# Flamingo block on one core: logits interleaved with feed-forward products instead of transposes, and a new slot order on every engine

### What does this kernel compute?

```python
# 64 batches: x [256, 256], ctx [77, 256], mask [256, 77]; all float32, mask int32
def norm(x): return (x - mean(x)) / sqrt(var(x) + 1e-5)
q = norm(x) @ W.T + b
p = softmax(q @ ctx.T + (1 - mask) * -1e9)
x = x + tanh(g_xattn) * (p @ ctx)
x = x + tanh(g_ffn) * (norm(x) @ sign(w_ffn).T)
```

### What was edited?

TensorE begins a slot with the logits of batch t, alternating with the x1_hi products of batch t - 3 (before: t - 2, at the slot's end). The x1_lo products, the xs transpose, the x1 transposes, the half fold and the attention product follow, and the probabilities of batch t are transposed at the end of the same slot. VectorE begins with x1_lo of t - 3, then x1 of t - 2, and then reduces the logits of t. ScalarE runs both exponentials, then x_t, m_sb, x1_hi, ffn_scaled and p_t, and scales only the first half of the rows of xs; GpSimd scales the second half. GpSimd takes both norms in one addition and one power. The gate of the attention is a scale of p_t, so the product c1 is gone. Stores go out a slot later, and the pipeline has one slot more. Ahead of the loop, ScalarE asks for an exponential at once, the sum of the weights' rows and the eviction of the first two x_t are split between ScalarE and VectorE, the first fold uses two PSUM banks, and the preparation of the feed-forward weights is spread over the slots 0 to 2.

The core of the diff, in the order GpSimd, ScalarE, VectorE, TensorE. Removed lines, which are in the kernel above, are mostly left out.

```diff
+            def scale_last(n):
+                j = T - 1
+                pool.tensor_scalar(xs[:, n % R, j], x_in[:, n % N, j], rstd[:, norm1_at(n), 0, j:j + 1],
+                                   shift1[:, n % R, j:j + 1], ALU.mult, ALU.add).then_inc(xs1_done, 1)
...
+                kinds = slice(0 if exists(t0, r + 3) else 1, 2 if exists(t0, r - 3) else 1)
                 if exists(t0, r + 1):
                     pool.wait_ge(mask_loaded[(r + 1) % N // 2], landed(t0, r + 1))
                     at_least(pool, logits_done, t)
...
+                if exists(t0, r + 3):
+                    pool.wait_ge(stats1_done, t + 4)
+                if exists(t0, r - 3):
+                    pool.wait_ge(stats2_done, t - 2)
+                if kinds.start < kinds.stop:
+                    add_eps(i, kinds)
                 if exists(t0, r + 1):
                     negmask(r + 1)
...
+                if kinds.start < kinds.stop:
+                    power(i, kinds, t + 4)
+                    pool.wait_ge(rstd_done, t + 4)
+                if exists(t0, r - 3):
+                    pool.tensor_tensor(c2[:, (r - 3) % R], rstd[:, i, 1], gate_ffn[:], ALU.mult).then_inc(c2_done, 1)
+                if exists(t0, r + 3):
+                    shift(r + 3, t + 4)
+                if exists(t0, r - 4):
+                    pool.wait_ge(ffn_scaled_done, t - 3)
+                    if exists(t0, r - 8):
+                        pool.wait_ge(y_stored[i], landed(t0, r - 8, R))
+                if exists(t0, r + 3):
+                    pool.wait_ge(shift1_done, t + 4)
+                    at_least(pool, xt_psum, t)
+                if exists(t0, r - 4):
+                    pool.tensor_tensor(y[:, i, T - 1], ffn_scaled[:, r % 2], x1[:, i, T - 1],
+                                       ALU.add).then_inc(y_last_done, 1)
+                if exists(t0, r + 3):
+                    scale_last(r + 3)
...
+            def transposed_half(n):
+                act.wait_ge(xt_psum, n + 1)
+                act.activation(x_t[:, n, 0], xt_ps[:, 0], ACT.Copy).then_inc(xt_done, 1)
...
+            act.activation(first_exp[:], one[:], ACT.Exp)
...
+                begins = isinstance(t, int) and t == 0
+                if begins:
+                    transposed_half(1)
+                if exists(t0, r):
+                    act.wait_ge(logits_done, t + 1)
+                    at_least(act, pt_psum, t - 1)
+                    for j in range(T):
+                        ins = act.activation(prob[:, r % 2, j], neg_l[:, r % 2, j], ACT.Exp, scale=-1.0,
+                                             bias=neg_max[:, r % R, j:j + 1],
+                                             accum_out=prob_sum[:, r % R, j:j + 1])
+                    ins.then_inc(exp_done, 1)
                 if r % 2 == 0 and exists(t0, r + 2) and not squares(t0, r + 2):
...
+                    keys_step((r // 2 + 1) % 2, t // 2 + 2 if t < 4 else 4)
+                if begins:
+                    act.wait_ge(gates_loaded, 2 * DMA)
+                    act.activation(g_tanh[:], g_raw[:], ACT.Tanh).then_inc(tanh_ready, 1)
+                if exists(t0, r + 1) and not begins:
+                    act.wait_ge(xt_psum, t + 2)
+                    at_least(act, l_psum, t)
+                    act.activation(x_t[:, (r + 1) % 2], xt_ps[:], ACT.Copy).then_inc(xt_done, 1)
+                if r % 2 == 0 and exists(t0, r + 2):
+                    m_step(0, (r // 2 + 1) % 2, t + 3)
+                if r % 2 == 1 and exists(t0, r + 1):
+                    m_step(1, (r // 2 + 1) % 2, t + 3)
+                if exists(t0, r - 2):
+                    act.wait_ge(x1t_psum, t - 1)
+                    at_least(act, ffn_psum, t - 3)
+                    act.activation(x1_hi[:, r % 2], x1t_ps[:], ACT.Copy).then_inc(hi_done, 1)
+                if isinstance(t, int) and t == 2:
+                    act.wait_ge(wft_psum, 1)
+                    for i in range(C):
+                        ins = act.activation(wf_t[:, i], ffn_ps[i][:, 0:D], ACT.Copy)
+                    ins.then_inc(wft_ready, 1)
                 if exists(t0, r - 3):
                     act.wait_ge(c2_done, t - 2)
                     act.wait_ge(ffn_psum, t - 2)
                     at_least(act, y_last_done, t - 4)
                     act.activation(ffn_scaled[:, (r - 3) % 2], ffn_ps[T - 1][:, 0:D], ACT.Copy,
                                    scale=c2[:, (r - 3) % R, T - 1:T]).then_inc(ffn_scaled_done, 1)
...
+                if begins:
+                    scale_rows(0, 2)
+                    act.wait_ge(tanh_ready, 1)
                 if exists(t0, r):
...
+                    act.wait_ge(pt_psum, t + 1)
+                    at_least(act, pv_psum, t - 1)
+                    act.activation(p_t[:, r % 2], pt_ps[0:K, 0:S], ACT.Copy,
+                                   scale=g_tanh[0:K, 0:1]).then_inc(pt_done, 1)
                 if exists(t0, r + 3):
...
+                    scale_rows(t0, r + 3)
...
+                if exists(t0, r - 3):
+                    dve.wait_ge(hi_done, t - 2)
+                    dve.tensor_tensor(x1_lo[:, (r - 3) % 2], x1t_ps[:], x1_hi[:, (r - 3) % 2].bitcast(F32),
+                                      ALU.subtract).then_inc(lo_done, 1)
                 if exists(t0, r - 2):
...
+                    i = (r - 2) % R
+                    dve.wait_ge(pv_psum, t - 1)
+                    dve.wait_ge(recip_done, t - 1)
+                    at_least(dve, y_last_done, t - 5)
+                    for j in range(T):
+                        ins = dve.scalar_tensor_tensor(out=x1[:, i, j], in0=pv_ps[:, j],
+                                                       scalar=recip[:, i, j:j + 1],
+                                                       in1=x_in[:, (r - 2) % N, j],
+                                                       op0=ALU.mult, op1=ALU.add)
+                    ins.then_inc(x1_done, 1)
+                if exists(t0, r):
+                    dve.wait_ge(l_psum, t + 1)
+                    dve.wait_ge(negmask_done, t + 1)
                 if exists(t0, r - 1):
                     dve.wait_ge(exp_done, t)
                     dve.reciprocal(recip[:, (r - 1) % R], prob_sum[:, (r - 1) % R]).then_inc(recip_done, 1)
+                if exists(t0, r):
+                    for j in range(T):
+                        ins = dve.tensor_tensor_reduce(out=neg_l[:, r % 2, j],
+                                                       in0=l_ps[:, j * K:(j + 1) * K],
+                                                       in1=neg_mask[:, r % 2, j], scale=1.0, scalar=3.0e38,
+                                                       op0=ALU.add, op1=ALU.min,
+                                                       accum_out=neg_max[:, r % R, j:j + 1])
+                    ins.then_inc(logits_done, 1)
+                if isinstance(t, int) and t == 0:
+                    transposed_half(1)
+                    stats1(0, 3)
+                    signs_step[0] = signs()
+                if isinstance(t, int) and t == 1:
+                    dve.wait_ge(prep_step, signs_step[0])
+                    centred_signs()
+                if exists(t0, r - 2):
+                    i = (r - 2) % R
+                    dve.wait_ge(x1_done, t - 1)
+                    at_least(dve, ve_done, t + 1)
+                    moments(x1, i, norm2_at(r - 2), 1, stats2_done)
                 if exists(t0, r - 3):
                     i = (r - 3) % R
                     dve.wait_ge(ffn_psum, t - 2)
...
                                                        scalar=c2[:, i, j:j + 1], in1=x1[:, i, j],
                                                        op0=ALU.mult, op1=ALU.add)
                     ins.then_inc(y_done, 1)
...
                 if exists(t0, r + 4):
...
+                    stats1(t0, r + 4)
...
+            m_step(1, 0, 2, 2, pt_ps)
+            transpose_halves(0)
+            warm_up(2)
...
+                    if isinstance(t, int) and t < 2:
+                        pe.wait_ge(xt_half_done, t + 1)
                     if r % 2 == 0:
                         pe.wait_ge(m_done, t + 2)
                     at_least(pe, logits_done, t)
+                for j in range(T):
+                    for c in range(C):
+                        if exists(t0, r):
+                            ins = pe.matmul(l_ps[:, j * K:(j + 1) * K], x_t[:, r % 2, c, j * P:(j + 1) * P],
+                                            m_sb[:, c, r % R], start=(c == 0), stop=(c == C - 1))
+                            if (j, c) == (T - 1, C - 1):
+                                ins.then_inc(l_psum, 1)
+                        if exists(t0, r - 3):
+                            if (j, c) == (0, 0):
+                                pe.wait_ge(hi_done, t - 2)
+                                at_least(pe, y_done, t - 3)
+                                if isinstance(t, int) and t == 3:
+                                    pe.wait_ge(wft_ready, 1)
```

(140 more changed lines are left out.)

294 lines of the change are left out of this document (96 added, 198 removed).

### What does the profiler show before the change?

How to read it: one execution, slowest core, us unless ns; L and a number is a source line. 1 busy time by engine, 2 the same in 40 slices (tenths; PEclk the granted TensorE clock), 3 DMA queues, 4 the chain that set the end, 5 groups by cost and what they waited for, 6 DMA issues and landing times.

```text
span 284.2 us, 9372 instructions
## 1 busy us (share of the span) xinstructions
PE 272.5 (96%) x2222; PEld 261.9 (92%) x2222; DVE 247.9 (87%) x815; ACT 244.8 (86%) x709; POOL 214.2 (75%) x585
## 2 busy tenths in 40 slices
PE   7689999999999999999999999999999999999982
PEld 6678999999999999999999999999999999999961
DVE  3678999999999999999999999999999999998882
ACT  1588999999999999999999999999999999999642
POOL 2546878887888788888878888888788878885543
PEclk9999999999999999999999999999999999999999
DMA  6906778798877788788878777877778878841212
GB/s 189 278 24 207 241 239 253 217 297 234 253 260 253 258 262 258 241 265 238 256 225 278 257 247 249 265 245 251 237 266 258 250 242 275 266 150 74 77 70 78
DMA packets 61762, 63.83 MB, mean 225 GB/s; under 512 B 24688, under 2 KB 38064, under 8 KB 61744
## 3 DMA queue, kind: packets, MB, share of 16 engines
q1 hardware_dynamic: 60896, 63.10, 70.9%
q10 hardware_dynamic: 848, 0.53, 0.6%
HBM read 32.15 MB, written 16.78 MB: 172 GB/s over the span
## 4 chain that ended last, share of the span: by engine, by line
PE 90%; ACT 3%; DMA 1%; issue 1%; POOL 1%; DVE 1%; POOLq 0%; SPq 0%; ACTq 0%
PE ffn_ps L747 22%; PE pv_ps L729 19%; PE l_ps L710 16%; PE ctx_ps L633 12%; PE x1t_ps L716 9%; PE xt_ps L669 6%; PE pt_ps L693 5%; DMA ctx_v<-in_ctx_dram 1%; ACT xs L393 1%; PE xt_ps L672 1%; PE ctx_ps L623 1%; POOL y L367 1%; POOL rstd L329 0%; ACT L400 0%; DVE x_lo L588 0%
## 5 line engine op out<-in xcount | busy, mean ns | idle before, releaser
L329 POOL TENSOR_TENSOR rstd<-ve,minus_half 128x2 f32<-128x2 f32 x128 | 89.0, 695 | 10.0
L710 PE MATMUL l_ps<-m_sb,x_t 128*128 128x77 f32 x512 | 77.7, 255 | 0.8 <-ACT m_sb L406 0.5
L710 PEld LDWEIGHTS l_ps<-m_sb,x_t 128*128 128x128 f32 x512 | 74.6, 191 | 1.5 <-ACT x_t L431 0.8
L716 PE MATMUL x1t_ps<-ident,x 128*128 128x128 f32 x256 | 68.8, 273 | 0.0
L393 ACT ACTIVATE xs<-x_in,shift,rstd 128x256 f32<-128x256 f32 x126 | 68.1, 590 | 0.0
L729 PE MATMUL pv_ps<-ctx_v,p_t 77*128 77x256 f32 x256 | 66.2, 380 | 1.0 <-ACT p_t L448 1.0
L747 PE MATMUL ffn_ps<-wf_t,x_hi 128*128 128x256 f32 x256 | 55.6, 299 | 2.5 <-DVE x_lo L588 2.4
L596 DVE SCALAR_TENSOR_TENSOR x<-pv_ps,c,x_in 128x256 f32<-128x256 f32 x128 | 55.5, 476 | 1.3 <-PE pv_ps L729 1.3
L588 DVE TENSOR_TENSOR x_lo<-x1t_ps,x_hi 128x512 fp32r<-128x512 f32 x64 | 44.2, 691 | 13.9 <-ACT x_hi L462 10.8
L367 POOL TENSOR_TENSOR y<-ffn_scaled,x 128x256 f32<-128x256 f32 x64 | 46.5, 727 | 9.4 <-ACT ffn_scaled L455 9.3
L747 PE MATMUL ffn_ps<-wf_t,x_lo 128*128 128x256 f32 x256 | 50.7, 279 | 0.0
(11 more groups left out here) (53 smaller groups left out, 425.4 us busy)
## 6 DMA issues: line engine op xcount, KB each, us to landing
x_in<-in_x_dram SPq DMA_DIRECT2D x64, 256.0 KB, 2.8
out_dram<-y SPq DMA_DIRECT2D x64, 256.0 KB, 2.4
xs_r<-xs SPq DMA_DIRECT2D x56, 256.0 KB, 2.3
ctx_v<-in_ctx_dram SPq DMA_DIRECT2D x32, 154.0 KB
mask_in<-in_mask_BxSxS_ik_dram SPq DMA_DIRECT2D x32, 154.0 KB, 3.3
ctx_sq<-in_ctx_dram SPq DMA_DIRECT2D x116, 40.0 KB, 2.1
wq_raw<-in_L_xattn_W_dram ACTq DMA_DIRECT2D x1, 256.0 KB, 4.0
wf_raw<-in_L_ffn_weight_dram ACTq DMA_DIRECT2D x1, 256.0 KB, 5.4
```

Of the source, the lines that this page charges most:

```text
L329: pool.tensor_tensor(res[:, i], ve[:, i], minus_half[:], ALU.pow).then_inc(res_done, 1)
L710: ins = pe.matmul(l_ps[:, j * K:(j + 1) * K], x_t[:, r % 2, c, j * P:(j + 1) * P], m_sb[:, c, r % R], start=(c == 0), stop=(c == C - 1))
L716: ins = pe.transpose(x1t_ps[:, c, j * P:(j + 1) * P], x1[:, (r - 2) % R, j, c * P:(c + 1) * P], ident[:])
```

### How fast was the old version?

| what | value |
| --- | --- |
| time, median of 3 | 285.54 us (285.54 to 285.55) |
| profiled execution, its own time | 286.03 us |
| its span | 284.2 us |
| PE busy | 272.5 us, 96% |
| VectorE (DVE) busy | 247.9 us, 87% |
| ScalarE (ACT) busy | 244.8 us, 86% |
| GpSimd (POOL) busy | 214.2 us, 75% |
| chain that ended last, PE | 90% |

### What was predicted before the run?

The prediction took a ring of waits through VectorE and ScalarE to bound the kernel: 285.5 + 7 for the slots - 4 for the start = 288.5, taken as 288 us, range 278 to 292.

### Faster or slower?

Slower: a run takes 3.9% more time than it did.

The changed kernel takes 297.5 us (median of 10 runs, 295.64 to 298.58) beside 286.01 us of the kernel before in 10 runs: a ratio of 1.0393, 95% interval 1.0362 to 1.0423, so slower by 3.9%. The profiled execution of the changed kernel has a span of 294.6 us, 10.4 us more than before. First its page: busy time of each engine, and the chain that ended last.

The account below looks back on a forecast made before the run.

Parts of the forecast that it names:

- No matmul is removed; only their order changes: TensorE's middle stretch: same matmuls in a new order, with no cost counted for the reordering; present slot 4.06 us.
- The ring through VectorE and ScalarE: Waits from x_hi of one slot to the next, closing once per slot in 4.18 us, 0.12 above the present slot.
- The way to the other side: Ring pieces overlap more, TensorE still paces, slot up to 0.08 us shorter, 5 us in all: 276.5 us; faster 0.34.
- The start: Before the steady slots: early exponential table, split first x_t and less work in between save 3.5 to 4.5 us.
- The drain: End of the kernel, after the last slots' logits: claimed to keep its length.
- The sum: Whole kernel: 285.5 + 7 - 4 = 288.5, taken as 288 us because part of the ring's first turns lie in the start.
- The slot's term: Steady slots: 0.12 us more per slot from the ring, over some 60 slots, +7 us.

### Why the direction was right and the size wrong

**Main cause.** The changed kernel is slower because TensorE, which was already busy all the time, needs 4.22 us for a slot (one batch through all stages) in place of 4.07 with the same matmuls: from the logits of batch 3 to those of batch 63 that is 9.7 of the 10.4 us of span. What it lost is the cover that the float32 transposes of x1 had between the logits passes. With that alternation alone undone in the old kernel, logits and transposes take 1.29 us in place of 1.16, its slot grows from 4.07 to 4.19 us, the same 60 slots by 7.0 us, and its time from 287.3 to 293.7 us. So 7.0 of the 9.7 us are shown to be the lost alternation. Another 0.7 us are two waits of TensorE that the old kernel does not have, one for the feed-forward weights and one for a DMA copy of xs. No run isolates the last 2 us; 0.02 us a slot of it shows in the x1 transposes, which take 0.46 us in their new place and 0.44 in the old. The x1_hi products that took the transposes' place give nothing in return: with them taken out from between the logits again, the new kernel's slot is 4.21 us and logits and products take 1.36 us, against 1.37 alternated. No run put the x1 transposes back between the logits of the changed kernel, so that this would restore its 4.07 us is argued, not shown.

**The direction.** It was right by luck. The forecast had the kernel slower because a ring of waits would take over from TensorE; the kernel is slower, but TensorE paces it as it paced the old one.

**"No matmul is removed; only their order changes", taken as costing nothing.** This step failed. The prediction priced TensorE's new order at zero or better. Two logits passes with one x1 transpose took 0.29 us before. The same passes with one x1_hi product take 0.34, and the x1 transposes, now alone, 0.46 us a slot. The trace of before held the price: the eight logits passes of batch 0 run alone there in 0.92 us (10.69 to 11.61) and four float32 transposes of xs alone in 0.44 us (18.82 to 19.26), where the same twelve passes alternated take 1.16.

**The ring through VectorE and ScalarE (x_hi, x_lo, x1, logits reduction, exponentials, x_t, m_sb, x_hi), forecast to close in 4.18 us and to set the slot.** This step failed too; that its 4.18 us came close to the measured 4.22 us is luck. Moving x1_hi ahead of m_sb on ScalarE shortened the ring, and the slot stayed at 4.22 us (time 297.9 us beside 297.5). The changed kernel's ScalarE and VectorE show why, start and duration:

```profile
144.29 0.59 ACT L449 ACTIVATE x_hi<-x1t_ps 128x512 fp32r<-128x512 f32 x1
...
144.92 0.69 DVE L548 TENSOR_TENSOR x_lo<-x1t_ps,x_hi 128x512 fp32r<-128x512 f32 x1 [0.65 <-ACT x_hi L449]
...
145.53 0.87 DVE L556 SCALAR_TENSOR_TENSOR x<-pv_ps,recip,x_in 128x256 f32<-128x256 f32 x2
...
146.39 0.17 DVE L566 RECIPROCAL recip<-prob_sum 128x2 f32<-128x2 f32 x1
146.47 0.22 DVE L569 CUSTOM_DVE_ANT_0 neg_l<-l_ps,neg_mask 128x77 f32<-128x77 f32 x1
...
146.89 0.36 ACT L429 ACTIVATE prob<-neg_l,neg_max 128x77 f32<-128x77 f32 x1 [0.74 <-DVE neg_max L569]
...
147.59 0.57 ACT L441 ACTIVATE x_t<-xt_ps 128x512 f32<-128x512 f32 x1
...
148.32 0.30 ACT L394 ACTIVATE m_sb<-ctx_ps 128x154 f32<-128x154 f32 x1 [0.16 <-PE ctx_ps L631]
148.51 0.59 ACT L449 ACTIVATE x_hi<-x1t_ps 128x512 fp32r<-128x512 f32 x1
```

The ring's own work is 0.63 + 0.61 + 0.78 + 0.08 + 0.42 + 0.70 + 0.49 + 0.19 = 3.90 us, an estimate, since two of its terms (x1 0.87 less 0.09, x_t 0.57 less 0.08) take off an overlap with what follows. The other 0.32 us of the 4.22 are waits for TensorE: about 0.24 us from the end of that work to m_sb, of which the trace marks 0.16 as idle, and 0.08 at the reciprocal, which stands behind VectorE's wait for the logits. The forecast's terms were too long by 0.07 (reduction to exponential: 0.49 forecast, 0.42 measured) and by 0.22 (exponentials and m_sb: 1.11 forecast, 0.70 + 0.19 measured). The idle time of both engines (0.65 us ahead of x_lo, 0.74 ahead of the exponential) is mostly each one waiting for the other's links of the ring. It does not make the ring pace: the ring still has 0.32 us a slot to spare, and it follows TensorE.

**The way to the other side, TensorE's slot up to 0.08 us shorter for want of a wait for x_lo.** It did not come either. In the kernel before TensorE has no wait at all from the logits of batch 3 to those of batch 63, so there was none to save.

**The start, forecast 3.5 to 4.5 us shorter.** This step failed: it came out 0.7 us longer. The first logits begin 1.2 us and the second 2.3 us earlier, as meant. But the feed-forward weights' load, issued at 8.26 in place of 1.66 us, landed at 16.19; VectorE waited 4.1 us for it with the logits reduction of batch 1 behind it in its order; TensorE idled 3.0 us, and then ran about 4 us at a granted clock of 0.54 to 0.61, near 1.2 GHz. With the load issued early again the clock stays at 1.00 there, batch 3 starts 1.4 us ahead of the kernel before, and the time is 295.3 us. Even then the gain falls short of the forecast.

**The drain, forecast unchanged.** Right: 14.3 us from the last logits on in both.

**The sum.** 285.5 + 7 - 4 = 288.5, taken as 288, missed 297.5 by 9.5 us. Two terms hold 7.4 us of it: the 60 slots cost 9.7 us, not 7, and the start gave -0.7, not 4. The rest is 0.5 us of rounding down, 0.5 us by which the kernel before ran longer over 10 runs (286.0), and 1.1 us by which the medians differ more (11.5 us) than the spans of the two profiled executions (10.4). The slot's term was close by its number and wrong by its cause.

**Why a transpose covers and a product does not.** This stays open in part. All eight logits passes alone take 0.81 to 0.85 us, 0.10 to 0.11 a pass, though one has only 77 columns to stream; in a group with a float32 x1 transpose it is 0.29 us for three, 0.097 each. The Trainium skill, "TensorE: Matmul & The Clock Gate", section "LDWEIGHTS (loading the stationary operand)", puts a load of weights at about the number of columns over 1.2 in ns, by which an estimate for 128 columns is 107 ns. The logits passes alone agree with it (101 to 106 ns), so they may be bound by their weight loads; the groups, at 97 ns, go a little under it, and float32r transposes in a row, which load 128 columns too, take 75 ns in the changed kernel, well under it. The partners in float32r (the type of x1_hi and of the copies of xs) behave otherwise than those in float32: x1_hi products of 256 columns earn nothing (1.37 against 1.36 us), nor, as far as their time alone can be told, do transposes of xs of 128 columns (1.16 against 1.15), while x1 transposes, also of 128 columns but float32, earn 0.13. That points to the type rather than the length, and no run holds the length and the engine's other work fixed and changes the type alone. Whether the change between float32 and float32r itself costs the time, or the load of float32r weights hides less, no run here tells.

### What carries over to other kernels?

When an engine is busy throughout, price every reordering of its own work, from groups in the trace that run alone and groups that alternate, before looking for rings elsewhere: here neighbours changed the cost of the same passes by 0.13 us, 3% of the slot. To tell a ring that paces from slack that follows, shorten the ring by one link; if the slot of the engine thought to pace stays, the ring had time to spare, whatever idle times its engines show. And a load moved later in the start must be followed to whatever stands behind its first reader in program order.

### What did the runs show of the hardware that was not expected?

- Float32 passes of 77 columns cost TensorE 101 to 106 ns each among their like; in groups of two with a float32 transpose a pass takes 97 ns on the mean of the three, and four such groups 1.16 us in place of 1.29. With float32r products of 256 columns in that place there is no gain (1.37 against 1.36 us).
- Four float32r transposes of 128 columns took 0.30 us from start to start between float32r products and float32 transposes, and 0.40 us between the float32 fold and float32r products; four float32 ones 0.44 to 0.46 us. The start to start time of a group depends on what stands on either side.
- GpSimd's power over 128x4 elements took 1.02 us where one over 128x2 took 0.70 us (in the kernel before), so taking both norms at once saved about 0.37 us a slot (2 x 0.70 - 1.02) of an engine that set no time.
- After 3.0 us of idle TensorE the granted clock was 0.61 and then 0.54 over the next 4 us; with that gap removed it stayed at 1.00.
